# Order of the first loads, and of VectorE's first steps, in a graph attention kernel on eight cores

### Which function is being tuned?

```python
h = jnp.maximum(_layernorm(x), 0.0)
def _gat_heads(x, adj, W, a):
    Wh = jnp.einsum('bnf,hfo->bhno', x, W)
    f1 = jnp.einsum('bhno,ho->bhn', Wh, a[:, :O])
    f2 = jnp.einsum('bhno,ho->bhn', Wh, a[:, O:])
    e = f1[:, :, :, None] + f2[:, :, None, :]
    e = jnp.where(e > 0, e, 0.01 * e)
    e = jnp.where(adj[None, None] > 0, e, -1e9)
    attn = jax.nn.softmax(e, axis=-1)
    return jnp.einsum('bhnm,bhmo->bhno', attn, Wh)
h = elu(_gat_heads(h, adj, W_heads, a_heads))      # heads side by side: 1024 features
out = elu(_gat_heads(h, adj, W_out[None], a_out[None])[:, 0])
y = relu(out @ w1 + b1) @ w2 + b2 + out
x = x + layernorm(y) * ln_gamma + ln_beta
```

### Which lines change?

Two things. The load of the score vectors goes from ScalarE's queue to SyncE's, behind x of graph 0 and ahead of head 2's weights, and x of graph 1 is issued behind those. VectorE takes wa0 and wa1 ahead of graph 1's moments (LNs1), and wa2 ahead of graph 1's output (LNr1); TensorE takes Q0 ahead of hT1.

```diff
 PE_ORDER = """
-    warm0@0 hT0@1 ab0@2 ab1@3 ab2@4 ab3@5 Q2@6 Q3 hT1@7 Q0@0 Q4@1 Q6@2 ...
+    warm0@0 hT0@1 ab0@2 ab1@3 ab2@4 ab3@5 Q2@6 Q3 Q0@0 hT1@7 Q4@1 Q6@2 ...
 DVE_ORDER = """
-    LNs0 LNr0 aL0 LNs1 wa0 wa1 LNr1 wa2 wa3 wa4 wa5 LNs2 wa6 wa7 ...
+    LNs0 LNr0 aL0 wa0 wa1 LNs1 wa2 LNr1 wa3 wa4 wa5 LNs2 wa6 wa7 ...
@@ block.sync
             load_x(0)
+            sp.dma_start(a_in, a_heads_row.rearrange("h c o -> h (c o)").unsqueeze(0).to_broadcast([4, H, 2 * O1])
+                         ).then_inc(a_loaded, 16)
+            load_wheads(FIRST_HEADS[0])
             load_x(1)
-            for h in FIRST_HEADS:
+            for h in FIRST_HEADS[1:]:
                 load_wheads(h)
             sp.dma_start(adj_i, adj).then_inc(adj_loaded, 16)
@@ block.scalar
-            act.dma_start(a_in, a_heads_row.rearrange("h c o -> h (c o)").unsqueeze(0).to_broadcast([4, H, 2 * O1])
-                          ).then_inc(a_loaded, 16)
```

More of the change, by code:

```diff
@@ L38 @@
 PE_ORDER = """
-    warm0@0 hT0@1 ab0@2 ab1@3 ab2@4 ab3@5 Q2@6 Q3 hT1@7 Q0@0 Q4@1 Q6@2 Q1 Q5 F0@7 F1@3 hT2@4 S0@5 F2@7 hT3@3 S1@4
+    warm0@0 hT0@1 ab0@2 ab1@3 ab2@4 ab3@5 Q2@6 Q3 Q0@0 hT1@7 Q4@1 Q6@2 Q1 Q5 F0@7 F1@3 hT2@4 S0@5 F2@7 hT3@3 S1@4
     S2@5 S3@7 F3@3 hT4@4 Q7 PT0@5 S4@7 F4@3 S5@4 PT1@5 S6@0 S7@6 PT2@7 W0@3 W1@1 PT3@5 W2@4 W3@2 PT4@7 G4@5 PT5@0
@@ L53 @@
 DVE_ORDER = """
-    LNs0 LNr0 aL0 LNs1 wa0 wa1 LNr1 wa2 wa3 wa4 wa5 LNs2 wa6 wa7 LNb2 waS0 LNs3 MK0 Fl0 Fl1 LNb3 LNs4 woH0 woH1 Sm0
+    LNs0 LNr0 aL0 wa0 wa1 LNs1 wa2 LNr1 wa3 wa4 wa5 LNs2 wa6 wa7 LNb2 waS0 LNs3 MK0 Fl0 Fl1 LNb3 LNs4 woH0 woH1 Sm0
     LNb4 Fl2 LNr4 Hh2 woH3 Sr0 Hh3 Sm1 Sm2 Fl3 hTe4 Sm3 Sr1 PTe0 Qe0 Qe1 Fl4 Sr2 Qe2 PTe1 Sm4 Sr3 Sm5 Qe3 PTe2 PTl2
```

### What did one profiled run look like?

The page is one execution under the profiler, slowest core; times in us unless marked ns, Lnnn a source line. Parts: engine busy times, 40 slices in busy tenths (PEclk is TensorE's granted clock), DMA queues, the critical chain, the costliest instruction groups (busy, mean ns, idle before and its releaser), DMA issues.

```text
span 112.9 us, 2172 instructions; the slowest of 8 cores (112.4 to 113.1 us)
## 1 busy us (share of the span) xinstructions
PE 103.4 (92%) x697; PEld 92.6 (82%) x697; DVE 100.2 (89%) x287; ACT 68.3 (61%) x188; POOL 43.2 (38%) x48
## 2 busy tenths in 40 slices
PE   5889899999999999999999999999999999999500
PEld 2368688887987899999999899999999988889300
DVE  5798999999999999999998995889988879979670
ACT  2416289999999995993387554264782474418100
POOL 5112822579999508174000260500000001474940
PEclk9999999999999999999999999999999999999995
DMA  2999995100000000000000000000000000002044
GB/s 68 210 247 325 271 241 161 55 0 3 0 0 0 6 0 0 0 0 6 0 3 0 0 0 6 0 0 0 0 9 0 0 0 0 3 0 93 0 168 111
DMA packets 5406, 5.60 MB, mean 50 GB/s; under 512 B 644, under 2 KB 4740, under 8 KB 5396
## 3 DMA queue, kind: packets, MB, share of 16 engines
q1 hardware_dynamic: 5376, 5.44, 17.5%
q10 hardware_dynamic: 20, 0.03, 0.1%
HBM read 4.42 MB, written 1.05 MB: 48 GB/s over the span
## 4 chain that ended last, share of the span: by engine, by line
PE 77%; DVE 9%; DMA 5%; ACT 3%; SPq 1%; issue 1%; DVEq 0%
PE bank L471 12%; PE bank L465 8%; PE bank L464 8%; PE bank L463 8%; PE bank L587 7%; PE bank L589 7%; PE bank L588 7%; PE bank L655 6%; DMA z<-in_L_gnn_W_heads_dram 5%; PE bank L557 3%; PE bank L618 3%; PE bank L538 2%; PE bank L601 2%; DVE z_shift L894 2%; PE bank L628 2%; DVE ot L879 1%
## 5 line engine op out<-in xcount | busy, mean ns | idle before, releaser
L1102 POOL TENSOR_TENSOR rstd<-ve,half_power 128x2 f32<-128x2 f32 (+1 forms) x10 | 6.9, 693 | 31.4 <-DVE ve L819 31.4
L587 PE MATMUL bank<-wout_h,h_h 128*128 128x256 f32 x64 | 18.8, 293 | 0.0
L589 PE MATMUL bank<-wout_h,h_l 128*128 128x256 f32 x64 | 18.1, 282 | 0.0
L588 PE MATMUL bank<-wout_l,h_h 128*128 128x256 f32 x64 | 18.1, 282 | 0.0
L1137 POOL TENSOR_TENSOR h_l<-elu_out,h_h 128x512 fp32r<-128x512 f32 x5 | 6.6, 1327 | 18.9 <-DVE h_h L1058 12.1
L463 PE MATMUL bank<-g_h,wheads_h 128*128 128x256 f32 x48 | 13.7, 285 | 0.0
L465 PE MATMUL bank<-g_h,wheads_l 128*128 128x256 f32 x48 | 13.6, 283 | 0.0
L464 PE MATMUL bank<-g_l,wheads_h 128*128 128x256 f32 x48 | 13.6, 283 | 0.0
L727 ACT ACTIVATE elu_exp<-elu_exp 128x512 f32<-128x512 f32 x16 | 9.7, 629 | 6.2 <-DVE elu_exp L928 6.1
L702 ACT ACTIVATE z<-z,z_shift 128x128 f32<-128x128 f32 x32 | 12.5, 412 | 0.0
L588 PEld LDWEIGHTS bank<-wout_l,h_h 128*128 128x128 f32 x64 | 12.2, 191 | 0.1
(11 more groups left out here) (137 smaller groups left out, 292.6 us busy)
## 6 DMA issues: line engine op xcount, KB each, us to landing
z<-in_L_gnn_W_heads_dram SPq DMA_DIRECT2D x4, 256.0 KB, 5.8
elu_out<-in_L_gnn_W_out_dram SPq DMA_DIRECT2D x2, 512.0 KB, 9.8
x_in<-in_x_dram SPq DMA_DIRECT2D x3, 256.0 KB, 7.0
out_dram<-z SPq DMA_DIRECT2D x3, 256.0 KB, 2.8
w_f<-in_L_gnn_w_dram SPq DMA_DIRECT2D x2, 256.0 KB, 9.2
x_in<-in_x_dram SPq DMA_DIRECT2D x2, 128.0 KB, 2.4
ao_all<-in_L_gnn_a_out_dram SPq DMA_DIRECT2D x1, 256.0 KB, 10.7
out_dram<-z SPq DMA_DIRECT2D x2, 128.0 KB, 3.1
```

Source lines behind the costliest of these rows:

```text
L587: pe.matmul(psum, h1_h[:, p % 2, head, o, cols], wo_h[:, k, :], start=(k == 0), stop=False)
L588: pe.matmul(psum, h1_h[:, p % 2, head, o, cols], wo_l[:, k, :], start=False, stop=False)
L589: mm = pe.matmul(psum, h1_l[:, p % 2, head, o, cols], wo_h[:, k, :], start=False, stop=(k == KH - 1))
```

### How fast was the old version?

| | before |
|---|---|
| time, median of 3 (lowest to highest) | 115.9 us (115.34 to 116.57) |
| profiled execution: time | 116.17 us |
| span of the page's core, of all cores | 112.9 us, 112.4 to 113.1 us |
| granted TensorE clock, die 0 and die 1 | 0.989, 0.987 |
| busy share PE, DVE, ACT, POOL | 92%, 89%, 61%, 38% |
| chain that ended last: PE, DVE, DMA | 77%, 9%, 5% |

### Did it help?

Slower: a run takes 0.63% more time than it did.

The changed kernel is slower: 116.58 us (median of 20) against 116.13 us (median of 20 of the kernel before, in the same comparison), ratio 1.0063 with the 95% interval 1.0036 to 1.009.

A forecast was written before the change was run, and what follows sets the result against it. VectorE and TensorE in turn were taken to hold the slowest core's first 15 us, TensorE alone the end from about 28 us. Score rows 0.4 us earlier, only partly kept, gave 115.9 - 0.3 = 115.6 us, between 114.9 and 116.3.

The forecast's parts named there:

- the forecast's own sum for core 0: First 15 us: VectorE gains 0.9 - 0.35 = 0.55 us, less what later loads cost; score rows 0.4 us earlier.
- VectorE's chain of work ahead of the score rows sets their start: First 15 us, slowest core: VectorE works without a gap after the spreading; TensorE waits 0.59 us, score rows start at 14.88.
- The gap ahead of the products: VectorE, before the weight products: they must wait for the spreading matmul, about 0.35 us that graph 1's statistics filled.
- The vectors come near 4.2 instead of 5.2 us: Score vectors right behind x of graph 0 on SyncE: their split on VectorE at about 5.05, 0.9 us earlier.
- The vectors' issue holds back every later load by 1.23 us: SyncE's queue: 1.23 us of issuing added ahead of every later load; head 3's weights may land half a microsecond later.
- Core 4 may lose 0.2 us: Core 4, split already at 4.93 and score rows at 14.21: no gain there, perhaps 0.2 us lost.
- Later products cost nothing beyond the gap: VectorE's new order: the sum charged it only the gap of about 0.35 us, with no other term for moved steps.
- A lead or lag at 14 us is only partly kept: ScalarE and VectorE are full until 28 us; core 4's 0.67 us lead over core 0 shortened its span only 0.2 us.
- The later loads could starve TensorE, 116.7 us: Rival: weights and x of graph 2 1.23 us later, TensorE starved after head 2, score rows near 15.5; no separate chance.

### Why was the prediction wrong?

The forecast was 115.6 us, 0.3 us less than before, with at most a small loss in a worse case; the kernel became slower, 116.58 us against 116.13, ratio 1.0063 (1.0036 to 1.009). **The main cause is the new order of the steps, which leaves VectorE idle for 0.76 us while TensorE spreads the score vectors.** The same order makes a second path as long, by way of the turned graph 1; removing either alone would not bring the time back. With the two lists changed and all loads as before, the slowest core's span is 0.95 us longer than before (ratio 1.0082, 1.0049 to 1.0115); with the loads changed and both lists as before, 0.4 us (ratio 1.0029, 1.0004 to 1.0055); with both, 1.3 us. (These are medians over executions; the kernel before has 113.0 us in the runs that the first two were compared with, and the last is counted against the same 113.0.)

In the forecast's own sum for core 0, the score rows (the two matmuls per graph that need all score weights) were to start 0.4 us earlier: 0.9 gained by the vectors, 0.35 lost by the gap, the rest lost by later loads. They started 0.39 us later (14.88 to 15.27): 0.55 gained by the vectors, and 0.93 lost from the split of the vectors to the score weights. In the median of the eight cores nothing was gained: the split came 0.45 us later, and the score weights 1.17 us later.

Step by step:

- *VectorE's chain of work ahead of the score rows sets their start.* Right, on every core: the score rows follow the closing copy of the score weights by 0.27 us before (13.56 to 13.83 on core 2) and by 0.26 us after (14.96 to 15.22).
- *The gap ahead of the products, in which VectorE waits for TensorE to spread the vectors, is about 0.35 us.* This is the step that failed first, and the term that cost most. The gap is 0.76 us. The trace of the kernel before had the signs of it: on the slowest core VectorE's split began at 5.97 us and its first product at 7.47, with the 0.74 us of the split and 0.76 us of graph 1's statistics in between, and no idle time shown; on two other cores VectorE stood idle for 0.31 and 0.20 us behind the same statistics, so that the wait there was longer than the filler. No idle time only says that the filler was at least as long as the wait. After the change the chain prices it: 0.14 us to TensorE's start, 0.48 us of matmul, 0.13 us back. With the first product alone moved ahead of graph 1's statistics, and nothing else changed, the score weights are ready 0.77 us later, at a ratio of 1.0057 (1.003 to 1.0083). By the Trainium skill ("Perfetto Trace Analysis", section on the per-instruction lifecycle), an instruction's wait for its semaphores and the propagation of its own semaphore lie outside the window that the profiler reports. The trace agrees: 0.27 of the 0.75 us appear as busy time of no engine.
- *The vectors come near 4.2 instead of 5.2 us, so the split gains 0.9 us.* Wrong for most cores. The 5.20 was core 0's, the latest of eight; on six cores ScalarE's rounding, which waits for the vectors, had begun by 3.89 us, and the split was held at 4.93 by VectorE's own work. After the change the rounding began at 4.48 to 4.74 us on seven cores, and the median split moved from 4.93 to 5.38 us, later and not earlier. Only cores 0 and 1 gained, 0.55 us (5.97 to 5.42) and 0.23 us (5.61 to 5.38). Moving this one load to SyncE, with all else as before, costs 1.0038 (1.0016 to 1.006). The prediction had core 4's split at 4.93 before it and treated it as the exception.
- *The vectors' issue holds back every later load by 1.23 us.* Too much: it took 0.79 us on SyncE, and the issue of the adjacency, behind the weights, began at 4.37 us instead of 3.58 to 3.69 on six cores (and 4.78 on core 0).
- *Core 4 may lose 0.2 us.* The right sign and the wrong size: its score rows came 0.88 us later (14.21 to 15.09).
- *Later products cost nothing beyond the gap.* Not said, but assumed by leaving it out. Moving graph 1's output and its turning back also delays, through ScalarE's and GpSimd's lists, the inverse root of graph 2 that VectorE needs ahead of the closing copy. It had 0.12 to 0.35 us of slack, and on the core followed back was delayed by 0.85 us. With graph 1's statistics back in the gap, and only its output and turning later, the kernel still takes 1.0066 (1.0045 to 1.0088) times the time before, and the score weights are ready 9.28 us behind the split instead of 8.64. The two costs do not add up: in the changed kernel VectorE comes to that root later by itself, because of the gap, and waits only about 0.1 us for it. From split to ready it takes 9.57 us there, 0.93 more, of which 0.76 is the gap. So filling the gap alone would not have brought the kernel back.
- *A lead or lag at 14 us is only partly kept.* Wrong for a shift of all cores. The score weights were 1.17 us later in the median and the median span 1.25 us longer. The comparison of two cores of one run, 0.67 us apart at 14 us and 0.2 at the end, didn't carry over.
- *The later loads could starve TensorE, 116.7 us.* The time came close to that rival's, but not by its mechanism: in the changed kernel TensorE shows a wait for weights on one core only, 0.22 us; its new waits are 0.20 us for graph 1's output and 0.47 us for the turned graph 1.

What stays open: by the spans the whole change costs 1.3 us, by the ratio 0.73 us (0.0063 of 116.13). The kernel before took 116.13 us in the median in that comparison and 115.29 and 115.3 us in the two sets of runs that the experiments were compared with, and of its 20 executions there only the profiled one has its spans kept: 113.1 us, with 3.07 us outside, where the changed kernel has 2.15 us and 42 executions of the kernel before in the other sets have 2.07 to 3.00 us. So the ratio is likely to understate the loss; why those executions had more time outside the span isn't known. That a second queue is the reason was tested by one small load issued from ScalarE in the changed kernel, and the time outside the span, 2.13 us in the median of four executions (2.10 to 3.14), speaks against it.

### What carries over to other kernels?

When an engine hands a result away and needs the answer, the round trip costs its full length unless other ready work stands in the list between. A trace without idle time there shows a filled wait, not a free one: before you move the filler away, take up to its full length as the price. Read an arrival time on all cores before you build a gain on it: the slowest core's may be the exception. And follow each delayed step through every engine's list, as lists in order tie steps together that share no data.

### What did the runs show of the hardware?

- The same load of 32 KB in 4 rows, issued from 0.73 us on from ScalarE's own queue, could be used at 3.39 to 5.20 us on the eight cores of one execution, a spread of 1.8 us. From SyncE, behind 128 KB of x and issued at 1.18 us, it could be used at 4.48 to 4.74 us on seven cores and 5.74 us on one. By the Trainium skill ("DMA: Bandwidth & Descriptors", section "Queues, rings and completion order"), ScalarE and SyncE each own a ring on each of the same 16 DMA engines, which take turns between the rings packet by packet. The earlier arrivals on the six cores agree with a load that need not stand behind x; no run here shows the turns themselves.
- Issuing it held ScalarE's sequencer 1.09 to 1.23 us and SyncE's 0.79 us, against 0.37 to 0.43 us for the first load of x or of one head's weights on SyncE after the change.
